# Attention and expert layer: preparation of sequences 1 to 3 and token routing moved into the attention units, PSUM banks regrouped, all units written out

## The chip, the cores and the metric

The kernel runs on one core of one Trainium2 chip. The metric is device time in microseconds (us), the median of several executions. Engines are named as in the profile: PE (TensorE, matrix products), PEld (its weight loads), DVE (VectorE), ACT (ScalarE), POOL (GpSimd), SP (SyncE, which here only issues DMAs; SPq in the rows). PSUM has eight banks, called bank 0 to 7 here, each 128 partitions by 512 float32.

## The reference, cut to what matters

Four sequences of 1024 tokens with 128 features are normalised, and the sum of causal attention (16 heads of 8 features, with rotary embedding), of a mixture of 8 experts with the best 2 for each token, and of the input itself is returned.

```python
def reference(x, Wq, Wk, Wv, Wo, router_w, w1, b1, w2, b2):      # x: (4, 1024, 128)
    xn = layernorm(x)
    q, k, v = (heads_of(xn @ W.T) for W in (Wq, Wk, Wv))           # 16 heads of 8
    q, k = rope(q, k)                                             # v * cos + rotate_half(v) * sin
    scores = where(causal, q @ k.T * 8 ** -0.5, -inf)
    attn = softmax(scores) @ v @ Wo.T
    probs = softmax(xn @ router_w.T)                              # 8 experts
    top_w, top_idx = top_k(probs, 2); top_w /= sum(top_w) + 1e-9
    y = relu(xn @ w1[e].T + b1[e]) @ w2[e].T + b2[e]               # hidden width 512
    return x + attn + sum(top_w * y[top_idx])
```

## The kernel before

**Stages.** A first stage prepares all four sequences (`sequence(b)` on PE, ACT and DVE, `split(b)` on POOL, a loop over b). For one sequence: the normalised rows (L776, into the tile `xn`, which SP copies to `xn_all` by DMA, L333) are transposed on PE (L1066), ACT copies them out of PSUM as `xnT` (L647), and PE makes four projections of 1024 columns (L1074: q, q with swapped features, k, k swapped), each in a pair of PSUM banks. DVE multiplies them by cosines and sines (L786, L793), POOL adds the two (L548), ACT makes a rounded high part (L665, L669), POOL the rest (L551), and SP stores both parts in the DRAM buffer `parts_d` (L340). PE also makes router logits (L1079) and values (L1084), which ACT copies out (L651, L654). Then DVE routes the tokens in small steps that each wait for the one before (L829 to L853 and L1001 to L1030), with counts that PE makes (L1096, L1097).

**Units.** A unit u is four heads of one sequence (16 units, 4 to a sequence). SP loads its queries and keys from `parts_d` into one of four tiles `stack` three units ahead (L356). In each unit there are 12 steps: (c, kb) is a block of 128 keys against up to 512 queries, 512, 384, 256 and 128 wide for the first half of the queries, then 512 five times, 384, 256 and 128. In its step j PE does this, in this order (L1161 to L1181):

```python
for h in range(HG):
    if more(u, ahead):
        score(u + ahead, (r + ahead) % 4, n, h)   # L1142, scores of step j + 2, one head
    if h % 2 and todo:
        score_item(*todo.pop(0))                  # L1118 and mask L1125, an item
...
products(u, r, j)                                 # L1157, probabilities times values of step j
```

`score` writes one of banks 0, 1, 2 in turn; ACT takes the exponential of each out of PSUM (L702), so that the score of a head waits for the exponential of three heads before. `products` accumulates four heads side by side in bank 3. POOL masks the diagonal block (L608).

**Items.** For the row maxima of a later unit PE computes scores a second time, as 20 items to a unit. An item is two heads, up to 2 x 512 columns, in banks 4 and 5 or banks 6 and 7 in turn, with causal masks added by small products (L1125). DVE reduces each with one instruction (`read_item`, L864). After the last item DVE joins the maxima (`split_max`, L872 to L881), PE transposes them (L1132), DVE copies the rows (L892), and SP stores them into the `stack` tile by four DMAs (L374, `stack<-mrow`), for which PE waits before the first score of that unit.

**Order.** The engines' programs are joined by semaphores alone. `all_units` runs units 0 to 3 written out, 4 to 11 as two passes of a loop of four, and 12 to 15 written out. Between units 11 and 12 the experts run: 72 tiles of 128 slots (L1199, L1208, L1217), fed by 64 KB loads (L482). SP issues the reload of the input into `acc` (L479, 2 MB) and the first four tile loads after unit 3. The 64 indirect scatters of rows to the experts' slots (L582) are POOL's in units 0 to 3, after a 4.6 MB zeroing of the slots (L522); the experts' weights (4.1 MB) are one DMA that SP issues in unit 1 (L395). Units 12 to 15 also gather and add the experts' results (L591, L932), and the end projects the heads (L1254).

## Time and profile before

| | |
|---|---|
| median of 3 runs | 819.78 us (819.68 to 823.0) |
| the profiled execution | 819.68 us |
| its span, first to last instruction | 817.8 us |
| mean granted TensorE clock | 0.923 of full speed |
| instructions in the trace | 19208 |
| DMA | 71.40 MB, mean 87 GB/s |

The span is cut in stretches by two marks: the start of unit 0 (its first score, L1142) and the ends of units, each of which is DVE's copy of the second half's heads out of PSUM (L898). Unit 0 starts at 151.5 us, unit 11 ends at 533, the experts take 533 to 675, and the last unit ends at 808. Times of single instructions are from the timeline. A PE instruction's duration includes its way through the array, so that successive ones overlap, and their starts tell the pace.

### The profile page before, as it was taken

To read this page: it belongs to the slowest core of one execution; us is meant where nothing else is said; L and a number is where in the kernel's file an instruction comes from. 1 tells how busy PE (TensorE), PEld (TensorE's weight loads), DVE (VectorE), ACT (ScalarE), POOL (GpSimd) and SP (SyncE) were. 2 spreads that over 40 slices of the span, in tenths; PEclk is the share of its full clock that TensorE was granted. 3 is DMA by queue.
4 is the path that set the end of the run, shared out by engine and by line. 5 is a ranking of instruction groups with operands and counts; after the bars stand their busy time and mean duration, and the time that the engine had idled before them with its cause. 6 is when DMAs were issued, how large, how long until landed. Compare 5 with 4: busy or idle time off the path is not lost.

```text
span 817.8 us, 19208 instructions
## 1 busy us (share of the span) xinstructions
PE 700.6 (86%) x5654; PEld 417.3 (51%) x5654; DVE 576.7 (71%) x977; ACT 448.5 (55%) x1089; POOL 258.8 (32%) x305
## 2 busy tenths in 40 slices
PE   1887427689699999999879999999999998989897
PEld 1455323434344444435334444489999993444344
DVE  5454279688577797788657797766666668999434
ACT  3722010266465676676546676666666666667541
POOL 3344240266557612112102112100000006677731
PEclk9988655599979999999979999999999999999689
DMA  8045969415642463233130332212222225111724
GB/s 232 28 136 137 192 144 250 58 48 86 250 87 65 75 160 56 29 61 52 17 61 18 48 61 36 29 52 68 68 67 67 67 61 97 45 49 47 174 74 139
DMA packets 60744, 71.40 MB, mean 87 GB/s; under 512 B 9791, under 2 KB 47903, under 8 KB 60475
## 3 DMA queue, kind: packets, MB, share of 16 engines
q1 hardware_dynamic: 56588, 62.18, 33.8%
q0 software_dynamic: 4096, 8.40, 3.7%
q8 instruction: 41, 0.67, 0.3%
q14 instruction: 19, 0.15, 0.1%
HBM read 41.11 MB, written 26.67 MB: 83 GB/s over the span
## 4 chain that ended last, share of the span: by engine, by line
PE 55%; DVE 7%; ACT 6%; issue 3%; DMA 2%; POOL 0%; SPq 0%; ACTq 0%; DVEq 0%; POOLq 0%
PE bank L1142 15%; PE bank L1157 14%; PE bank L1199 8%; PE bank L1217 8%; ACT probs L702 5%; DVE mx L864 5%; PE bank L1118 5%; PE bank L1125 2%; DMA stack<-mrow 1%; PE bank L1208 1%; DMA k_high<-slots_out_d,slot 1%; PE bank L1240 1%; DVE xn_all L932 1%; PE bank L1254 1%; PE bank L1132 0%
## 5 line engine op out<-in xcount | busy, mean ns | idle before, releaser
L702 ACT ACTIVATE probs<-bank 128x512 f32<-128x512 f32 (+3 forms) x768 | 318.5, 493 | 237.6 <-PE bank L1142 234.4
L864 DVE TENSOR_REDUCE mx<-bank 128x2 f32<-128x1024 f32 (+3 forms) x320 | 344.2, 1114 | 81.6 <-PE bank L1125 70.9
L1142 PE MATMUL bank<-stack 64*128 64x512 f32 (+3 forms) x768 | 239.2, 440 | 43.3 <-ACT probs L702 21.9
L1142 PEld LDWEIGHTS bank<-stack 64*128 64x128 f32 x768 | 108.9, 191 | 222.1 <-ACT probs L702 160.9
L608 POOL TENSOR_SCALAR_AFFINE_SELECT probs<-probs 128x512 f32<-128x512 f32 x128 | 81.7, 640 | 441.2 <-ACT probs L702 291.9
L1118 PE MATMUL bank<-stack 64*128 64x512 f32 (+3 forms) x768 | 178.1, 404 | 5.2 <-DVE mx L864 4.9
L1157 PE MATMUL bank<-probs,vst 128*32 128x512 f32 (+3 forms) x1536 | 169.2, 514 | 1.9 <-POOL probs L608 1.8
L1118 PEld LDWEIGHTS bank<-stack 64*128 64x128 f32 x768 | 88.3, 199 | 13.0 <-DVE mx L864 12.2
L1199 PE MATMUL bank<-tiles_s,staged 128*128 128x128 f32 x576 | 77.7, 278 | 0.8 <-ACT tiles_s L707 0.8
L1125 PE MATMUL bank<-masks_b 64*128 64x128 bf16 (+1 forms) x1024 | 77.8, 219 | 0.0
L1217 PE MATMUL bank<-staged,q_high 128*128 128x128 f32 x576 | 76.3, 275 | 0.5 <-DVE k_high L965 0.5
L1199 PEld LDWEIGHTS bank<-tiles_s,staged 128*128 128x128 f32 x576 | 70.0, 192 | 2.1 <-ACT tiles_s L707 1.2
L1217 PEld LDWEIGHTS bank<-staged,q_high 128*128 128x128 f32 x576 | 70.0, 192 | 0.8 <-issue 0.6
L591 POOL DMA_INDIRECT k_high<-slots_out_d,slot x64 | 61.9, 968 | 22.2 <-issue 11.8
L717 ACT COPY staged<-early 128x516 f32 x72 | 44.8, 622 | 43.0 <-DVE q_high L974 38.9
L582 POOL DMA_INDIRECT slots_in_d<-xn_all,slot x64 | 62.0, 969 | 17.0 <-issue 16.5
L974 DVE TENSOR_SCALAR q_high<-bank,staged 128x128 f32<-128x128 f32 x144 | 43.9, 346 | 20.6 <-PE bank L1199 18.0
L1157 PEld LDWEIGHTS bank<-probs,vst 128*32 128x32 f32 x1536 | 30.9, 109 | 40.8 <-ACT probs L702 16.3
L1125 PEld LDWEIGHTS bank<-masks_b 64*128 64x128 bf16 x1024 | 39.3, 101 | 23.4 <-issue 15.6
L728 ACT ACTIVATE q_high<-bank,staged 128x128 f32<-128x128 f32 x144 | 44.8, 361 | 1.1 <-PE bank L1217 1.1
L1074 PE MATMUL bank<-xnT,w_proj 128*128 128x512 f32 x64 | 32.5, 667 | 11.3 <-ACT xnT L647 11.3
L965 DVE COPY k_high<-bank 128x128 f32<-128x128 f32 x72 | 21.0, 291 | 27.4 <-PE bank L1217 27.4
(116 smaller groups left out, 435.1 us busy)
## 6 DMA issues: line engine op xcount, KB each, us to landing
stack<-parts_d SPq DMA_DIRECT2D x96, 128.0 KB
slots_in_d<-probs SPq DMA_DIRECT2D x1, 4608.0 KB, 20.6
tiles_s<-slots_in_d SPq DMA_DIRECT2D x72, 64.0 KB, 1.8
slots_out_d<-k_high SPq DMA_DIRECT2D x72, 64.0 KB, 1.5
early<-in_w_experts SPq DMA_DIRECT2D x1, 4112.0 KB, 19.8
parts_d<-early SPq DMA_DIRECT2D x8, 512.0 KB, 5.1
stack<-parts_d SPq DMA_DIRECT2D x64, 64.0 KB
heads_d<-xnT SPq DMA_DIRECT2D x124, 18.0 KB
```

The lines of the kernel that those rows point to most:

```text
L582: pool.indirect_dma_start(out=slots_in_d, out_offset=bass.IndirectOffsetOnAxis(ap=slot[:, k2, t:t + 1], axis=0), in_=xn_all[:, t, :], in_o ...
L591: pool.indirect_dma_start(out=got[n % GOT], out_offset=None, in_=slots_out_d, in_offset=bass.IndirectOffsetOnAxis(ap=slot[:, k2, t:t + 1], ...
L608: pool.affine_select(out=t, in_=t, compare_op=ALU.is_ge, fill=0.0, base=0, pattern=[[0, HG], [1, P]], channel_multiplier=-1).then_inc(s["d ...
L702: nc.scalar.activation(probs[n % 3][:, h, q0:HALF], st_of(at)[:, 0:HALF - q0], ACT.Exp, scale=SCALE).then_inc(s["probs_made"], 1)
L717: nc.scalar.copy(w_s[r % 2][:, 0:F + FC], early[:, bass.ds(e * WIDE, F + FC)]).then_inc(s["w1_staged"], 1)
L864: v.tensor_reduce(to, src.rearrange("p g (a k) -> p g a k", k=w), AX_X, ALU.max, negate=True).then_inc(s["scores_read"], 1)
L1118: last = mm(at[:, col:col + w], qstk[r][g][:, hp, qb * P:(qb + 1) * P], kstk[r][g][:, hp, c * HALF:c * HALF + w], start=True, stop=not dia ...
L1125: last = mm(at[:, col:col + P - k * HALF_P], pick_b[k][rows, :], hide_b[k][rows, :], start=False, stop=k == 1)
L1142: mm(st_of(at)[:, 0:HALF - q0], kstk[r][g][:, hp, kb * P:(kb + 1) * P], qstk[r][g][:, hp, c * HALF + q0:(c + 1) * HALF], start=True, stop=True
L1157: last = mm(pv[32 * h:32 * h + 32, q0:HALF], vst[r % 2][:, kb, h, :], probs[n % 3][:, h, q0:HALF], start=kb == 0, stop=kb == 4 * c + 3)
L1199: last = mm(at[:, col:col + P], w_s[r % 2][:, f * P:(f + 1) * P], xtT[r % 2], start=True, stop=True)
L1217: last = mm(pv[:, 0:C], hid[r % 2][:, f * P:(f + 1) * P], w_s[r % 2][:, F + FC + f * C:F + FC + (f + 1) * C], start=f == 0, stop=f == FC - 1)
```

## The change

- **Sequences.** Only sequence 0 is prepared ahead of unit 0. Pieces of the others ("guests": transposes T, half projections Q, QS, K, KS of 512 columns, values with logits V) go through bank 7, one at a time. Those of sequence 1 stand around unit 0's items, those of sequences 2 and 3 at given steps of units 0 to 4, after the step's products. ACT copies each out of PSUM in the midst of its exponentials; POOL does the cosine and sine products that DVE did.
- **Banks and items.** Items use banks 4 and 5 for two heads ("pair") and bank 6 for one head ("one"), alternating, 12 of each to a unit, all 512 columns wide. The 16 maxima of 128-column blocks are joined by three small reductions.
- **Order in a step.** Two scores, an item, half of the products where the step is wide, two scores, the other items, the rest of the products.
- **Routing** on DVE is cut up over the steps of units 5 and 6, scatters move to units 7 to 10, the slots' zeroing to six DMAs in units 1 to 6, the weights to four in units 6 to 9.
- **Between units 11 and 12** SP now issues the 2 MB reload of `acc`, waits until the heads of unit 11 are stored, and then issues the first tile loads.
- All units are written out. `xn_all` is written directly by DVE, without SP's DMA. The copies of the heads (L898) stay on DVE.

```diff
-    with eng.Fori(1, B - 1) as b:            # all_units: on every engine but ACT, which looped over single units
-        for r in range(G):
-            unit(b * G + r, r)
+            for u in range(LAST):
+                unit(u)
+            experts()
+            for u in range(LAST, UNITS):
+                unit(u)
...
+    wide = [([(7, 0, 4)], 28), ([(6, 0, 4)], 15), ([(5, 0, 4)], 22), ([(4, 0, 4)], 10), ([(7, 4, 4)], 29),
+            ([(3, 0, 4)], 24)]
+    mixed = [([(0, 0, 1), (2, 0, 3)], 3), ([(4, 4, 1), (6, 4, 3)], 11), ([(1, 0, 2), (5, 4, 2)], 18)]
+    pairs = [(hp, None, m, True) for m in mixed for hp in range(PAIRS)] + [(0, None, w, False) for w in wide]
+    ones = [(1, g, w, False) for w in wide for g in range(2)]
+    return [item for both in zip(pairs, ones) for item in both]
...
+def guest_places(pieces):
+    for b in range(2, B):
+        u, k = 2 * (b - 2), pieces.index((b, "T", 0))
+        at = [(u, j) for j in range(8, 12)] + [(u + 1, j) for j in (0, 1, 8, 9, 10, 11)] + [(u + 2, j) for j in range(3)]
...
-        FIRST, TURN = 8, 7
-        TILES_OF_STEP = [2, 2, 2, 1, 2, 2, 2, 0, 2, 2, 2, 1]
-        TILES_OF_STEP_0 = [2, 3, 3, 2, 3, 3, 2, 0, 0, 0, 0, 0]
+        TURN = 6
+        ITEMS_OF_STEP = [1, 1, 3, 2, 3, 2, 2, 2, 2, 1, 3, 2]
+        AT_START = 4
+        ITEMS_OF_STEP_0 = [3, 3, 4, 3, 4, 3]
...
+        SCATTERS = {u: [1, 0, 0, 10, 2, 1, 0, 2] for u in range(7, 11)}
...
# SP, unit(u)
+                    for written in parts_written:
+                        sp.wait_ge(written, 16 * PARTS * ((u + 3) // G + 1))
+                    load_queries(u + 3)
+                    load_keys(u + 3)
+                if u in ZERO_UNITS:
+                    zero_slots(u)
                 store_heads(u, 0)
+                if u in WEIGHT_UNITS:
+                    load_weights(u)
+                if u + 1 < UNITS:
+                    store_max_rows(u + 1)
+                if u in (1, 3):
+                    keep_parts((u + 3) // 2, 0)
+                if u in (2, 4):
+                    keep_parts((u + 2) // 2, 1)
# SP, between units 11 and 12 (before: ahead of unit 4, without the wait)
             def before_tiles():
                 load_acc()
+                for c in range(2):
+                    sp.wait_ge(heads_stored[c], 64 * LAST)
                 for j in range(4):
                     load_tile(j, j)
# SP, the first stage
+            keep_parts(0, 0)
+            sp.wait_ge(s["stack_cleared"], len(stacks))
+            load_ones()
+            load_queries(0)
+            keep_parts(0, 1)
+            sp.wait_ge(parts_written[1], 16 * PARTS)
+            load_keys(0)
+            for u in range(1, 3):
+                load_queries(u)
+                load_keys(u)
+            keep_parts(1, 0)
+            store_max_rows(0)
+            keep_parts(1, 1)
# POOL, after step 3 of units 1 and 3 (queries), 2 and 4 (keys)
+            def turn_half(b, kind, i):
+                pool.wait_ge(s["guest_read"], piece(b, kind + "S", i) + 1)
+                k.done(pool.tensor_tensor(t[:, h], t[:, h], cos_s[:, h], ALU.mult))
+                step(pool.tensor_tensor(r[:, h], r[:, h], sin_s[:, h], ALU.mult))
+                pool.tensor_tensor(r[:, h], r[:, h], t[:, h], ALU.add).then_inc(s["roped"], 1)
# ACT
+                nc.scalar.copy(to[:, i * HALF:(i + 1) * HALF], guest).then_inc(s["guest_read"], 1)
...
+                        if h == 1:
+                            place = divmod(u * NS + n - 3, NS)
+                            if place in GUEST_AT and GUEST_AT[place] < COUNTS:
+                                read_guest(GUEST_AT[place])
# DVE
+                    if u == 5:
+                        choose(j)
+                    if u == 6:
+                        place_tokens(j)
# PE
+            def make_guest(at):
+                if at:
+                    pe.wait_ge(s["guest_read"], at)
...
+                    last = mm(guest, w_proj[w], xnT[:, i * HALF:(i + 1) * HALF], start=True, stop=True)
...
+            def in_two(n):
+                c, kb, q0 = STEPS[n]
+                return kb > 0 and HALF - q0 > 2 * P
# PE, unit(u), step j
+                    for h in range(2):
+                        if scored:
+                            score(u + ahead, n, h)
+                    for item in items[:first_items]:
                         score_item(*item)
+                    if middle > q0:
+                        products(u, j, q0, middle)
+                    for h in range(2, HG):
+                        if scored:
+                            score(u + ahead, n, h)
...
+                    for item in items[first_items:]:
+                        score_item(*item)
+                    products(u, j, middle, HALF)
+                    if (u, j) in GUEST_AT:
+                        make_guest(GUEST_AT[u, j])
# PE, the start
+            for at in range(piece(1, "K", 0)):
+                make_guest(at)
+            following = list(range(piece(1, "K", 0), piece(2, "T", 0)))
             for n in range(NI):
+                score_item(0, n)
+                if n % 2 and following:
+                    make_guest(following.pop(0))
```

## Rows read from the trace of the kernel before

**Rows 1.** The page, its first part: busy time of the engines.
```profile
PE 700.6 (86%) x5654; PEld 417.3 (51%) x5654; DVE 576.7 (71%) x977; ACT 448.5 (55%) x1089; POOL 258.8 (32%) x305
```

**Rows 2.** Windows: length; busy PE, PEld, DVE, ACT, POOL; clock, DMA, GB/s.
```profile
151.50:192.00 40.50, 36.73 (x311) 18.98 (x311) 29.40 (x35) 23.74 (x56) 23.63 (x28) 0.90 0.17 42
192.00:229.00 37.00, 30.15 (x259) 14.49 (x258) 24.79 (x29) 20.12 (x49) 21.91 (x27) 0.90 0.66 181
...
318.85:348.04 29.19, 27.94 (x259) 13.10 (x260) 23.86 (x29) 19.85 (x49) 5.44 (x9) 1.00 0.31 45
...
406.46:445.01 38.55, 30.77 (x259) 14.46 (x260) 24.14 (x28) 20.03 (x49) 5.44 (x9) 0.87 0.21 36
687.00:729.00 42.00, 37.78 (x319) 16.71 (x320) 40.59 (x70) 26.85 (x63) 29.78 (x35) 1.00 0.22 54
```

**Rows 3.** Timeline of the first stage: start, us, engine, instruction, [idle before <-releaser].
```profile
17.17 1.64 DVE L759 BATCH_NORM_STATS2 staged<-early 128x6 f32<-128x128 f32 x8 [3.25 <-DMA early<-in_x]
18.71 9.45 PE L1074 MATMUL bank<-xnT,w_proj 128*128 128x512 f32 x16 [5.62 <-ACT xnT L647]
21.95 10.60 ACT L673 CAST stack<-probs 128x4096 fp32r<-128x4096 f32 x3
...
27.40 2.37 POOL L548 TENSOR_TENSOR early<-early 128x1024 f32<-128x1024 f32 x1 [14.07 <-DVE early L793]
55.90 7.13 PE L1074 MATMUL bank<-xnT,w_proj 128*128 128x512 f32 x16 [1.10 <-ACT xnT L647]
66.49 6.65 SPq L347 DMA_DIRECT2D stack<-probs  x8
...
93.36 1.22 DVE L793 TENSOR_TENSOR early<-bank,tabs 128x1024 f32<-128x1024 f32 x1 [14.38 <-DMA parts_d<-early]
```

**Rows 4.** Timeline: unit 0's items and its first score.
```profile
121.49 19.94 DVE L864 TENSOR_REDUCE mx<-bank 128x4 f32<-128x1024 f32 x18 [0.59 <-PE bank L1125]
...
151.49 1.19 PE L1142 MATMUL bank<-stack 64*128 64x512 f32 x3 [6.79 <-DVE tiles_s L1030]
```

**Rows 5.** Timeline of one 512-wide step of unit 6.
```profile
362.57 0.50 PE L1142 MATMUL bank<-stack 64*128 64x512 f32 x2
...
363.10 2.07 ACT L702 ACTIVATE probs<-bank 128x512 f32<-128x512 f32 x4 [0.77 <-PE bank L1142]
363.75 0.49 PE L1142 MATMUL bank<-stack 64*128 64x512 f32 x1 [0.22 <-ACT probs L702]
363.83 0.63 PE L1118 MATMUL bank<-stack 64*128 64x512 f32 x2
364.40 1.06 PE L1157 MATMUL bank<-probs,vst 128*32 128x512 f32 x8
365.39 0.62 PE L1142 MATMUL bank<-stack 64*128 64x384 f32 x3
```

**Rows 6.** Groups by shape, 242 to 400 us: busy, mean ns, idle before.
```profile
L864 DVE TENSOR_REDUCE mx<-bank 128x2 f32<-128x1024 f32 x66 | 77.9, 1222 | 6.9 <-PE bank L1118 4.4 <-PE bank L1125 2.1
L864 DVE TENSOR_REDUCE mx<-bank 128x4 f32<-128x512 f32 x12 | 8.3, 693 | 8.9 <-PE bank L1125 8.9
```

**Rows 7.** Windows: length, DVE busy, clock, DMA, GB/s; the two stretches of the routing.
```profile
98.40:117.60 19.20, 14.43 (x23) 0.59 0.50 128
142.95:151.40 8.45, 7.73 (x23) 0.50 0.59 81
```

**Rows 8.** The chain of waits in unit 1.
```profile
213.81 8.73 DMA stack<-mrow
```

**Rows 9.** DMA issues: KB each, median us to landing.
```profile
early<-in_w_experts SPq DMA_DIRECT2D x1, 4112.0 KB, 19.8
...
parts_d<-k_high SPq DMA_DIRECT2D x4, 512.0 KB, 4.1
...
xn_all<-in_x SPq DMA_DIRECT2D x1, 0.5 KB, 8.8
```

**Rows 10.** Timeline: the first transpose of the experts.
```profile
533.48 0.30 PE L1208 MATMUL bank<-const_s,tiles_s 128*128 128x128 f32 x1 [0.86 <-issue]
```

More of the change, by code:

```diff
@@ L737, in experts @@
                 all_tiles(act, tile)
-            act.wait_ge(s["slots_zeroed"], 16)
-            unit(0)
-            with act.Fori(1, LAST) as u:
+            for u in range(LAST):
                 unit(u)
@@ L746, in _ @@
             unit(LAST, LEAD)
-            with act.Fori(LAST + 1, UNITS) as u:
+            for u in range(LAST + 1, UNITS):
                 unit(u)
@@ L834, in _, with best @@
-            step(v.tensor_tensor(m1, m1, wide(r_s[:, 0, :]), ALU.mult))
-            for n, one in enumerate((one1, one2)):
+            flat = "p t e -> p (t e)"
+            et = "p (e t) -> p e t"
+            total, upto, place, _ = rt2
+            place = place.rearrange("p (t e) -> p t e", e=E)
+            earlier = guest[:, 0:NT * E].rearrange("p (t e) -> p t e", e=E)
+            inblock = guest[:, NT * E:2 * NT * E].rearrange("p (t e) -> p e t", e=E)
+            def best(n):
                 step(v.reduce_max(share[:, n, :], m1, AX_X))
@@ L1035, in _ @@
+            for u in range(LAST):
+                unit(u)
+            experts()
+            for u in range(LAST, UNITS):
+                unit(u)
             for c, n in ((0, H), (1, H - HG)):
@@ L1103, in _ @@
[L1103 to L1119 removed]
+            pe.wait_ge(s["w_loaded"], 16)
@@ new lines, in score_item @@
+            def score_item(u, n):
+                hp, g, (runs, _), _ = ITEMS[n]
+                if g is None:
+                    at, halves_of, made = u * NP + n // 2, (0, 1), "pair_made"
+                    if at:
+                        pe.wait_ge(s["pair_read"], at)
+                    banks = [two[:, 0, :], two[:, 1, :]]
+                else:
+                    at, halves_of, made = u * NO + n // 2, (g,), "one_made"
+                    if at:
+                        pe.wait_ge(s["one_read"], at)
+                    banks = [one, one]
+                col = 0
+                for qb, kb, blocks in runs:
+                    w = blocks * P
+                    diagonal = kb + blocks - 1 == qb
+                    for i in halves_of:
+                        last = mm(banks[i][:, col:col + w], qstk[u % 4][i][:, hp, qb * P:(qb + 1) * P],
+                                  kstk[u % 4][i][:, hp, kb * P:kb * P + w], start=True, stop=not diagonal)
@@ L1170, in unit @@
-                    for h in range(HG):
-                        if more(u, ahead):
-                            score(u + ahead, (r + ahead) % 4, n, h)
-                        if h % 2 and todo:
-                            score_item(*todo.pop(0))
-                    for item in todo:
-                        score_item(*item)
-                    if j == TURN and more(u, 1):
-                        turn_max(u + 1, (r + 1) % 4)
-                    products(u, r, j)
-                    if isinstance(u, int) and (u, j) in PROJECTS:
-                        project(PROJECTS[u, j])
```

953 lines of the change are left out of this document (503 added, 450 removed).

## The prediction

> **What bounds the kernel now.** I read the page first: no engine is full over the whole span, PE comes closest with 86% [rows 1]. The share is a mean over unlike stages, so I cut the span at the start of unit 0, the ends of units, and the experts, and asked for windows. Four things are to be seen.
>
> First, 151.5 us pass before unit 0's first score [rows 4]. In them the engines wait for each other in a ring: in the last sequence DVE's sine product stood 14.38 us until a DMA had stored the parts of the sequence before [rows 3]. Second, an undisturbed unit takes 29.2 us at full clock with DVE 23.9 and ACT 19.9 us busy [rows 2]. PE reads 27.9 us, but that counts the way through the array. The step itself shows the limit [rows 5]: the first two scores start at 362.57, the exponentials at 363.10, and the fourth score only at 363.75, when the first exponential is over; an item, products from 364.40, next step at 365.39. That is a ring of PE and ACT of 2.82 us, in which ACT works 2.07. Third, some units are longer: unit 0 with 40.5, unit 1 with 37.0, where PE waits 8.73 us for the maxima rows behind the experts' weights [rows 8], and unit 8 with 38.6, where the loop turns, 9.4 over the usual [rows 2]. Fourth, after the experts DVE is the bound, 40.6 of 42 us [rows 2].
>
> **Term A, start of unit 0.** The work of sequences 1 to 3 and the routing leave this stage; a chain for sequence 0 is left. DVE still reaches the third sequence's statistics at 17.2, since they wait for the same input loads [rows 3], then makes three products and sums of 1.22 us for the queries (about 23), the last statistics, the rest of the split (26.6), and the same three for the keys (30.3). ACT makes the keys' high part, then its last clearing of a stack at 10.60 / 3 = 3.5 us [rows 3]: 35. SP waits for that before the eight `ones` DMAs of 6.65 us [rows 3]: 41.6. Loads of queries, the keys' store and its landing of 4.1 us [rows 9], and the load of keys follow in one queue: about 55, where 3 us for the last landing is my estimate. PE's guests meanwhile run from 36, nine of 1.3 to 2.5 us, to about 52, so SP's queue decides. Then 24 items: DVE did 18 of about 1024 columns in 19.94 us, 1.11 each [rows 4]; twelve of those and twelve of about 0.65 are 21.1 us. Seven guests stand between them. A half projection is 2 of 16 records in 7.13 us, 0.89 us, at the higher clock and twice that at the lower [rows 3]; at the low one seven pairs of items with a guest take some 3.2 us and five without it 1.9, together 32. I take 27, between, since PE was at the low clock in all of the item stretch before but has denser work now: 82. Joining, transposing and storing the maxima add 6: **88**. Bounds 80 (high clock, quick loads) and 100. Against 151.5 that is -63.5.
>
> **Term B, unit 0.** It took 40.5, partly at the low clock [rows 2]. The same number of maxima is asked of DVE, four guests come in, some steps are better ordered: **39**, bounds 34 and 44, -1.5.
>
> **Term C, an ordinary unit.** Columns reduced stay the same, in 24 instructions instead of 20: 12 x 1.222 + 12 x 0.693 = 23.0 us against 14 x 1.222, 4 of 768 columns at some 0.96, and 2 x 0.693, 22.3 [rows 6]. With three joins for one DVE goes from 23.9 to 25.0 us. In a wide step the half products now stand where PE waited. Item to products took 0.57 us (363.83 to 364.40), products 0.99 [rows 5]. The new step is two scores 0.33, an item 0.36, half products 0.57, two scores 0.33, an item 0.36, half products 0.57: 2.52 instead of 2.82. The fourth score comes at about 1.26, behind the first exponential at 1.18, so the wait is gone; ACT's 2.07 fits. Six of twelve steps are split, five of them full: -1.7, so 27.5. DVE is late next: it has 2.8 us of work in steps with three items and the join in step 5, and at 25.0 of 27.5 it will hold PE up now and then. I take **28.0**, bounds 26.5 and 31.
>
> On this the Trainium skill speaks against the change: "TensorE: Matmul & The Clock Gate", section "The mechanism", says that a weight load overlaps running products only where the row groups differ. Scores use 64 rows and products all 128, so each split adds two changes that cannot overlap. My 0.57 us per half already holds one such change; by the rule alone, with a further load for each, the unit would gain nothing.
>
> **Term D, units 1 to 4.** Sequences 2 and 3 bring 26 guests: per sequence 2 transposes (0.6 us), 8 half projections (0.89 and 0.1 of change) and 3 value pieces (0.8, by their 128-column products), 11.6 us of PE (the projection from [rows 3], the others estimated from it by their columns). They stand at the end of steps on the same ring, so I count all of it as path but the 3 us of unit 0: 4 x 28 + 20 = **132**, bounds 120 and 142. ACT's reads of about half a us each and POOL's rotations (sixteen 512-wide operations for two tensors at 2.37 / 2 us [rows 3], between steps 3 and 8, which are about 12 us apart, 9.5 us to a unit) are beside this; without that cover a late POOL would hold the diagonal mask of step 8. Units 1 to 4 took 127.1 before, with the 7.8 us that unit 1 lost; that goes, as the weights now come in four DMAs of a quarter of 19.8 us [rows 9] issued some 8 us ahead of the rows. +5.
>
> **Term E, units 5 and 6.** The routing is 46 DVE instructions, 14.43 + 7.73 us [rows 7]. Three operations of the first stretch ran 2 us long beside POOL instead of 0.42; without that 9.3 + 7.7, and 0.04 between instructions, is 18.8 us. DVE becomes the bound: 2 x 25.0 + 18.8 + 1 = **70**, bounds 64 and 75, against 58.4: +11.5.
>
> **Term F, units 7 to 11.** 5 x 28.0 = **140** against 146 + 9.4 of the loop's turn: -15.5.
>
> **Term G, the start of the experts.** Before, the first transpose followed 0.8 us after unit 11's last copy, since the tiles had been loaded hundreds of us earlier [rows 10]. Now SP stores heads (1.4 us), issues the 2 MB reload, which landed after 8.8 us [rows 9], waits for the stores, and only then issues tile loads. They stand behind the reload in the same queue, and that a queue serves in order is what the 8.73 us of the maxima rows behind the weights show [rows 8]. So the first tile comes about 12 us after the copy: +11.5, all engines idle. PE will come out of that at the low clock: +3. **+14.5**, bounds 3 and 18.
>
> **Term H, experts, units 12 to 15 and end.** Code and data are the same, 817.8 - 532.7 = 285.1. DVE gets 1.1 us more in three units where it is the bound [rows 2], PE a little back in the last: **+2**.
>
> **Sum.** 88 + 39 + 132 + 70 + 140 = 469 to the end of unit 11, before 532.7. With 14.5 + 285.1 + 2: a span of 770.6. The profiled execution was 1.9 above its span, and the median of the runs 0.1 above that execution: **772.5 us**, I say 772. The scatters in units 7 to 10 and the zeroing I cost at nothing: POOL has 16 x 1.3 us more in a unit where it was busy 5.4 of 29.2, and such units ran undisturbed before. The row copies of `xn` that SP no longer makes lie in Term A.
>
> **The rivals.**
>
> *Single banks slow the units.* With one bank pair and one single bank PE may refill only while DVE reads the other. DVE's 0.69 us on a single bank is shorter than PE's item with masks and the wait to see it, and PE changes between 64 and 128 rows more often, the page's rule above. Units of 30.5 instead of 28: 9 x 2.5 + 1.5 = +24, **796 us**. For: DVE's 25.0 us in 28. Against: its idle before items is small (6.9 us in 66) [rows 6]. Chance 0.2.
>
> *Better cover.* Guests vanish in ACT's and PE's waits, the clock is high in the item stretch, DVE sets 26.5 a unit: A -8, B -3, units -13, guests -5: **743 us**. For: ACT idles 0.77 us before each step's exponentials [rows 5]. Chance 0.2.
>
> *The gap before the experts is hidden.* If tile loads interleave with the reload, G is 4: **762 us**. Against: rows 8. Chance 0.1.
>
> *Slower than before: written-out code starves for instructions.* The turn of the loop cost 9.4 us [rows 2], seen as PE waiting for nothing in the profile. Units 4 to 11 are now eight units of fresh code; were each to pay this, the time is 772 + 75 = **847**; it decides from 5.9 us a unit. Against: units 0 to 3 and 12 to 15 were already written out, and DVE is 97% busy in them [rows 2]. The Trainium skill, "Runtime: NRT & Kernel Launch", section "Instruction fetch mechanics", says that straight code is fetched ahead and a taken branch stalls; the trace agrees with both. Chance 0.03.
>
> **How the numbers follow.** The forecast has 0.47, its own range 758 to 786. The range from 744 to 800 takes in the rivals at 743 (half), 762 and 796, and leaves out under 2 in 10. A measurement of this kernel tells about 0.5% (4 us) from no change. Faster by more: 0.95, same 0.01, slower 0.04.
>
> **What would show it.** First score of unit 0 at 80 to 100; head copies of units 9 to 11 28 us apart, the fourth score of a wide step without a wait for an exponential; units 5 and 6 near 35 with DVE above 95%; a gap of 12 us before the first transpose of the experts, ended by a DMA; no wait of 8 us for `stack<-mrow`. I would be wrong above all if DVE and PE lock in the items (units over 30) or if the first stage ends outside 80 to 100.

## The result

| | before | after |
|---|---|---|
| median of the runs | 821.24 us (10 runs) | 854.15 us (10 runs) |
| profiled execution, its span | 819.68, 817.8 us | 854.06, 852.3 us |
| mean granted TensorE clock | 0.923 | 0.887 |

The ratio of after to before is 1.037, with a 95% interval from 1.033 to 1.041: slower by 3.7%, where 772 us (0.94) was forecast with a chance of 0.95 for faster. Ratios here leave out executions over 1.5% above the fastest of their kernel, so that they differ a little from those of the medians; the traces of e8 and e14 below are of such longer executions.

The page of the changed kernel, its first part, answers to [rows 1]:

```profile
PE 758.8 (89%) x6358; PEld 434.8 (51%) x6358; DVE 569.5 (67%) x1065; ACT 468.4 (55%) x1137; POOL 282.0 (33%) x340
```

TensorE is busy 58 us more than before, VectorE 7 less. Windows from the start of unit 0 show where, with the columns of [rows 2]: the item stretch ahead of unit 0, unit 0, units 1 to 4, units 5 and 6, unit 7, units 8 to 11, the experts with the first half of unit 12, and last one unit of the steady stretch.

```profile
55.87:94.80 38.93, 33.23 (x164) 17.46 (x165) 25.09 (x35) 6.19 (x14) 14.62 (x12) 0.59 0.35 72
94.80:148.80 54.00, 51.05 (x378) 25.23 (x377) 32.89 (x44) 25.69 (x59) 6.11 (x11) 0.70 0.18 42
148.80:300.40 151.60, 143.04 (x1295) 67.40 (x1294) 102.33 (x137) 95.59 (x231) 62.55 (x69) 1.00 0.35 83
300.40:375.50 75.10, 69.89 (x618) 32.41 (x615) 64.79 (x112) 41.32 (x98) 14.26 (x21) 0.86 0.32 72
375.50:413.50 38.00, 36.26 (x309) 16.92 (x305) 25.15 (x37) 20.53 (x48) 20.89 (x25) 0.78 0.38 90
413.50:542.90 129.40, 119.04 (x1216) 57.07 (x1214) 97.97 (x137) 81.69 (x191) 65.84 (x81) 1.00 0.34 81
542.90:711.60 168.70, 154.10 (x1297) 145.79 (x1297) 100.46 (x298) 100.47 (x304) 9.53 (x12) 0.92 0.28 78
478.10:510.50 32.40, 30.02 (x309) 14.47 (x306) 24.53 (x35) 20.43 (x49) 19.93 (x25) 1.00 0.32 70
```

The first stage did shrink: unit 0 begins at 94.8 us, 57 earlier than before. But the units are longer, all but unit 8, which had the turn of the loop before, and unit 15. A steady one takes 32.4 us at full clock against 29.2 in [rows 2], with VectorE at 24.5 and ScalarE at 20.4, both far from full. Term by term, in us:

| term | forecast | measured | off by |
|---|---|---|---|
| A, start of unit 0 | 88 | 94.8 | +6.8 |
| B, unit 0 | 39 | 54.0 | +15.0 |
| D, units 1 to 4 | 132 | 151.6 | +19.6 |
| E, units 5 and 6 | 70 | 75.1 | +5.1 |
| F, units 7 to 11 | 140 | 167.4 | +27.4 |
| G and H, experts to the end | 301.6 | 309.4 | +7.8 |

These add up to 81.7, the whole of the error in the span (852.3 - 770.6).

What fills the steady unit is seen in the timeline of unit 10 (478.1 to 510.5 us): start, us, engine, instruction, [idle before <-releaser]. Shown are the copy of the heads and the products that wait for it; an item of one head between scores and products; in step 4 VectorE's reductions and an item that waits for one; and in step 6 VectorE's joins, behind which TensorE transposes the maxima:

```profile
478.11 0.68 DVE L1056 COPY tiles_s<-bank 128x512 f32<-128x512 f32 x1
478.89 1.07 PE L1292 MATMUL bank<-probs,vst 128*32 128x512 f32 x8 [0.49 <-DVE tiles_s L1056]
...
480.05 0.44 PE L1248 MATMUL bank<-stack 64*128 64x512 f32 x1
...
480.43 0.53 PE L1292 MATMUL bank<-probs,vst 128*32 128x192 f32 x8
...
488.43 2.44 DVE L1017 TENSOR_REDUCE mx<-bank 128x1 f32<-128x512 f32 x3
...
489.17 0.49 PE L1248 MATMUL bank<-stack 64*128 64x512 f32 x1 [0.16 <-DVE mx L1017]
...
494.35 0.74 PE L1272 MATMUL bank<-stack 64*128 64x512 f32 x2
494.42 0.26 DVE L1040 TENSOR_TENSOR mneg<-const_s,mneg 128x16 fp32r<-128x16 f32 x2
495.02 0.33 PE L1263 MATMUL bank<-const_s,mneg 128*128 128x128 f32 x1
```

The waits of that unit, summed: engine, line and what it waited for, total us, times, longest.

```profile
PEld bank L1272 <- ACT probs L787: 6.9, 16, 0.9
...
PEld bank L1248 <- DVE mx L1017: 2.0, 5, 0.5
```

The loads of an item's weights wait 2.0 us in a unit for VectorE to empty the bank (L1017 is now `read_item`). The steady unit before (463.0 to 492.2 us) has no such row; the loads of its scores wait 10.5 us for ScalarE instead, the ring that the prediction saw:

```profile
PEld bank L1142 <- ACT probs L702: 10.5, 19, 0.8
```

The gap ahead of the experts is as forecast, and answers to [rows 10]:

```profile
542.88 0.68 DVE L1056 COPY tiles_s<-bank 128x512 f32<-128x512 f32 x1
...
545.23 0.84 SPq L534 DMA_DIRECT2D xn_all<-in_x  x1
546.17 8.53 SPq L537 DMA_DIRECT2D tiles_s<-slots_in_d  x5
...
553.90 0.45 PE L1347 MATMUL bank<-const_s,tiles_s 128*128 128x128 f32 x1 [11.96 <-DMA tiles_s<-slots_in_d]
```

### The profile page after: what moved, and what is told of

The parts are those of the page before. It is cut to its first block, busy times and chain, and to the rows that moved or that the text cites. A ratio compares the mean times of both kernels' runs of the same rounds, so it can differ in the third digit from the quotient of the medians.

```text
span 852.3 us, 18800 instructions
## 1 busy us (share of the span) xinstructions
PE 758.8 (89%) x6358; PEld 434.8 (51%) x6358; DVE 569.5 (67%) x1065; ACT 468.4 (55%) x1137; POOL 282.0 (33%) x340
## 4 chain that ended last, share of the span: by engine, by line
PE 47%; DVE 11%; issue 4%; ACT 2%; DMA 1%; POOL 1%; DVEq 0%; SPq 0%; POOLq 0%; ACTq 0%
PE bank L1292 11%; PE bank L1272 9%; PE bank L1338 8%; PE bank L1356 8%; DVE mx L1017 7%; PE bank L1248 6%; ACT probs L787 2%; PE bank L1255 2%; DVE tiles_s L1056 1%; PE bank L1347 1%; DMA tiles_s<-slots_in_d 1%; DVE xn_all L1094 1%; PE bank L1382 1%; PE bank L1399 1%; POOL k_high L653 0%
## 5 line engine op out<-in xcount | busy, mean ns | idle before, releaser
L787 ACT ACTIVATE probs<-bank 128x512 f32<-128x512 f32 (+3 forms) x768 | 328.3, 493 | 263.6 <-PE bank L1272 261.7
L1017 DVE TENSOR_REDUCE mx<-bank 128x1 f32<-128x512 f32 (+2 forms) x384 | 355.9, 954 | 164.4 <-PE bank L1255 99.7
L1272 PE MATMUL bank<-stack 64*128 64x512 f32 (+3 forms) x768 | 217.7, 464 | 17.9 <-ACT probs L787 15.8
L1248 PE MATMUL bank<-stack 64*128 64x512 f32 (+3 forms) x768 | 212.5, 431 | 17.8 <-DVE mx L1017 11.5
L1292 PE MATMUL bank<-probs,vst 128*32 128x256 f32 (+3 forms) x2304 | 199.5, 421 | 8.4 <-POOL probs L670 3.6
L1272 PEld LDWEIGHTS bank<-stack 64*128 64x128 f32 x768 | 98.1, 199 | 183.4 <-ACT probs L787 113.0
L1248 PEld LDWEIGHTS bank<-stack 64*128 64x128 f32 x768 | 106.9, 206 | 49.4 <-DVE mx L1017 36.5
L1255 PE MATMUL bank<-masks_b 64*128 64x64 bf16 (+1 forms) x1024 | 88.0, 221 | 0.0
L1292 PEld LDWEIGHTS bank<-probs,vst 128*32 128x32 f32 x2304 | 47.2, 111 | 63.1 <-issue 31.9
L1226 PE MATMUL bank<-xnT,w_all 128*128 128x512 f32 x48 | 34.6, 810 | 2.7 <-ACT early L744 2.0
```

The source lines that it names most:

```text
L787: nc.scalar.activation(probs[n % 3][:, h, q0:HALF], st_of(at)[:, 0:HALF - q0], ACT.Exp, scale=SCALE).then_inc(s["probs_made"], 1)
L1017: v.tensor_reduce(m, src, AX_X, ALU.max, negate=True).then_inc(s[read], 1)
L1248: last = mm(banks[i][:, col:col + w], qstk[u % 4][i][:, hp, qb * P:(qb + 1) * P], kstk[u % 4][i][:, hp, kb * P:kb * P + w], start=True, st ...
L1255: last = mm(banks[i][:, to:col + w], pick_b[k][rows, :], hide_b[k][rows, :], start=False, stop=k == 1)
L1272: mm(st_of(at)[:, 0:HALF - q0], kstk[u % 4][g][:, hp, kb * P:(kb + 1) * P], qstk[u % 4][g][:, hp, c * HALF + q0:(c + 1) * HALF], start=Tru ...
L1292: last = mm(pv[32 * h:32 * h + 32, begin:end], vst[u % 2][:, kb, h, :], probs[n % 3][:, h, begin:end], start=kb == 0, stop=kb == 4 * c + 3)
```

## The experiments

Ratios are to the kernel before, timed on the same chip in the same session; the change itself stands at 1.037. "Unit" is the length of units 8 to 11, from one copy of the heads of the second half to the next. Lengths of steps are the distances between the first scores of successive steps.

### The split of the products

In the changed kernel, products in one piece (e1_whole_products):

```diff
 def in_two(n):
-    return kb > 0 and HALF - q0 > 2 * P
+    return False
```

> The changed kernel with each step's products in one piece again, everything else as changed. Theory 1 (the split costs: each wide step changes twice more between the 64-row scores and the 128-row products): units 8 to 11 fall from 32.4 us to about 30.5, and the whole by about 16 x 1.9 = 30 us, from 854 to about 824. Theory 2 (the split saves as predicted, some 1.7 us a unit, and the added time comes from the items' places and banks): units rise to about 34 and the whole to about 880. Theory 3 (the split does nothing, since VectorE's items set these steps): units stay at 32.4 and the whole within 4 us of 854.

Unit 32.5 us instead of 32.4, ratio 1.041 (1.034 to 1.048). In the changed kernel the split gives 0.1 us a unit, neither the 1.7 of the prediction nor a loss. So it isn't the split that makes the kernel slower.

In the kernel before, the split alone (e2_before_split):

```diff
                     for h in range(HG):
                         ...
+                        if h == 1 and middle > q0:
+                            products(u, r, j, q0, middle)
...
-                    products(u, r, j)
+                    products(u, r, j, middle, HALF)
```

> The kernel before with the order of the change in its wide steps alone: two scores, an item, half of the products, two scores, the other items, the other half. Theory 1 (split costs): units rise from 29.2 to about 31, the whole from 821 to about 845. Theory 2 (split saves): units fall to 27.5 and the whole to about 797. Theory 3 (does nothing): 29.2, within 4 us of 821.

Unit 28.9 instead of 29.2, ratio 0.988 (0.981 to 0.996). But the median of all ten executions is 822.6 us against 822.4, so the whole isn't shown to be faster; the unit is. Steps 5 and 6 (the row in [rows 5] is such a step) fall from 2.84 to 2.46 us, a little more than the 0.3 forecast. But step 8 doesn't change, steps 1 and 7 rise by 0.1 and step 9 by 0.3. The timeline tells what sets these apart: among the six split steps only 5 and 6 make scores 512 columns wide, over which ScalarE takes longest. In steps 1, 7, 8 and 9 the scores are of 128, 384, 256 and 128 columns. In step 8:

```profile
482.92 0.38 PE L1142 MATMUL bank<-stack 64*128 64x256 f32 x2
483.34 0.66 ACT L702 ACTIVATE probs<-bank 128x256 f32<-128x256 f32 x2 [0.88 <-PE bank L1142]
```

Summed from one start of a TensorE instruction to the next, scores and items with the waits between them fall from 19.5 to 18.4 us in a unit, and products rise from 9.39 to 10.24 (144 records for 96): three quarters of what the waits gave is paid back at once.

By the Trainium skill ("TensorE: Matmul & The Clock Gate", section "The mechanism") a weight load overlaps running products only where the row groups differ, and by that rule the split would gain nothing. Measured is a gain of 0.3 and 0.1 us: the rule came closer than my 1.7.

### Items, places and banks

Items spread over the steps (e5_items_spread):

```diff
-ITEMS_OF_STEP = [1, 1, 3, 2, 3, 2, 2, 2, 2, 1, 3, 2]
+ITEMS_OF_STEP = [2, 2, 2, 1, 3, 2, 2, 3, 2, 2, 2, 1]
```

> The changed kernel with its 24 items placed over the 12 steps as [2,2,2,1,3,2,2,3,2,2,2,1] instead of [1,1,3,2,3,2,2,2,2,1,3,2], so that no three items stand ahead of the steps in which VectorE copies the heads (3 and 11). Theory 1 (VectorE runs behind where items crowd, and the products of steps 4 and 0 wait for its copies): step 4 falls from 3.75 to about 3.2 and steps 11, 0 together from 5.07 to 4.4, units from 32.4 to about 30.5, the whole by about 25 us. Theory 2 (each item costs TensorE the same wherever it stands, because the banks are refilled late): units stay within 0.5 of 32.4.

Unit 31.5, ratio 1.017 (1.008 to 1.026). Step 4 fell from 3.75 to 3.33 and steps 11 and 0 together from 5.07 to 4.14, as theory 1 has it, but step 7, which got a third item, rose from 2.97 to 3.90. Its three items are two of two heads and one of one head between them, and the second pair waits until VectorE has emptied the only pair of banks. The unit's 0.9 us are half of the forecast gain. In units 1 to 4, which hold the guests, the same spread brought nothing: 39.0, 38.4, 38.8 and 36.1 us, where the changed kernel has 38.6, 38.2, 38.6 and 36.3, at a clock of 1.00 in both.

The transpose of the maxima behind the items in step 6 (e6_turn_after_items; items `[2, 2, 2, 1, 3, 2, 1, 3, 3, 2, 2, 1]`, `turn_max` moved from the midst of step 6 to just before its products):

> As the run before (items spread), and in step 6 the transpose of the maxima stands behind the step's only item, just ahead of the products, instead of in the midst of the scores: items [2,2,2,1,3,2,1,3,3,2,2,1]. Theory (step 6 is long, 3.53 us, because TensorE waits there for VectorE's joined maxima): step 6 falls to about 2.8 and the unit by a further 0.7 against the run before. Rival (the wait only moves behind the products, since ScalarE's bank ring needs them): within 0.2 of the run before.

Unit 32.0, ratio 1.043 (1.034 to 1.052). Step 6 fell from 3.52 to 3.01, most of the way to 2.8, but the item taken from it made step 8 3.91 us long, now the step with two pairs. And the whole became 2.5% slower than the run before though its unit is only 0.5 longer. The windows of the second part of unit 0, in which both runs execute as many instructions, show the largest piece of it, first e5, then this run:

```profile
123.20:152.30 29.10, 27.06 (x251) 13.07 (x248) 19.41 (x29) 14.78 (x34) 3.18 (x5) 0.88 0.02 5
```

```profile
123.20:164.50 41.30, 40.15 (x251) 18.89 (x248) 19.42 (x29) 14.87 (x34) 3.17 (x5) 0.52 0.01 3
```

The column before the DMA share is the granted clock. At 0.52 instead of 0.88 the same 251 instructions took 12.2 us more, of the 33.3 by which the two spans differ.

A second bank for single heads (e7_two_single_banks), from unit 9's items on:

```diff
+def single(u, at):
+    return bank[:, 6 + (at % 2 if u >= 9 else 0), :]
...
-pe.wait_ge(s["one_read"], at)
+pe.wait_ge(s["one_read"], at - (u >= 9))
```

> The changed kernel, where single-head items from unit 9's on alternate between bank 6 and bank 7, which no guest uses any more; the places of items are unchanged. Theory 1 (one single bank and one pair make TensorE wait for VectorE to empty it): the steady units 8 to 10 fall from 32.4 to 30 or less. Theory 2 (the places of the items, that is VectorE's backlog, set the unit; banks do not): 32.4 within 0.5.

Unit 31.8, ratio 1.038 (1.029 to 1.048). Only step 4 changed, 3.75 to 3.18. Neither theory: the one bank for single heads costs 0.6, the rest is elsewhere.

The two heads of a block made together (e9_heads_paired), from unit 9's items on:

```diff
+if u >= 9:
+    if g:
+        return
+    halves_of = (0, 1)
...
-banks = [one, one]
+banks = [one, guest if u >= 9 else one]
```

> The changed kernel, where for units from 9 on the two single-head items of one block are made by TensorE together, at the place of the first, into banks 6 and 7, so that their products alternate between the two halves of the rows as in an item of two heads; VectorE reads them one by one at their old places. Theory 1 (a single-head item takes TensorE as long as one of two heads, 0.32 or 0.43 us, so that six are paid in excess): the steady units fall by 6 x 0.37 = 2.2 us, from 32.4 to about 30.2. Theory 2 (VectorE's backlog and the banks set the pace, not TensorE's work): 32.4 within 0.5.

Unit 31.9, ratio 1.044 (1.034 to 1.053). TensorE's part of theory 1 is right. In step 1 of a unit an item now has two heads, 2 x 512 columns, and from its start to the products behind it take 0.38 us:

```profile
479.28 0.45 PE L1252 MATMUL bank<-stack 64*128 64x512 f32 x2
479.66 0.53 PE L1296 MATMUL bank<-probs,vst 128*32 128x192 f32 x8
```

In the changed kernel the item of one head at that place takes 0.38 us too (480.05 to 480.43 above). A head on half of the rows costs TensorE what two heads on both halves cost. Summed over the unit, items with masks fell from 12.5 to 9.6 us. But scores with their waits rose from 9.4 to 11.8, and the unit fell by 0.5 only: steps 5, 7 and 11 became shorter, 0 and 10 longer by 0.2 each, and the longest ones, 4 and 6, stayed at 3.75 and 3.5. TensorE's saved work doesn't shorten those.

So each of these edits alone moved the unit by less than 1 us. The next run undid the regrouping as a whole (e12_two_pairs_late): from unit 9's items on, 18 items of two heads, all 512 wide, in banks 4, 5 and 6, 7 in turn, and with other places in the steps. The split of the products and the order in a step stay as changed.

```diff
+TWO_HEADS = ([(hp, None, m, True) for m in mixed for hp in range(PAIRS)]
+             + [(hp, None, w, False) for w in wide for hp in range(PAIRS)])
+plan_2 = plan_items([2, 2, 2, 1, 2, 2, 0, 2, 2, 1, 1, 1], TURN)
...
+if g is None and u >= NEW and n % 2:
+    at, halves_of, made = ob(u) + n // 2, (0, 1), "one_made"
+    pe.wait_ge(s["one_read"], at)
+    banks = [one, guest]
```

> The changed kernel, where the items of units from 9 on are 18 of two heads, all 512 columns wide, that alternate between the pairs of banks 4, 5 and 6, 7, placed [2,2,2,1,2,2,0,2,2,1,1,1]; before unit 9, and in all else, as changed. Theory 1 (the single-head items and the one pair of banks together cost what the unit is over): units 9 to 11 fall from 32.4 to 29.0 or less, since the split now works too, and the whole by some 10 us. Theory 2 (something else of the change, such as the written-out code, the order in a step or POOL's scatters, holds the unit): 31 or more.

Unit 29.15, ratio 1.002 (0.998 to 1.007). Theory 1: written-out code, POOL's scatters, the order in a step and the split are all still there, and the unit is back at its old length. The steady unit, and its waits:

```profile
463.20:492.40 29.20, 28.11 (x310) 13.72 (x306) 24.11 (x29) 20.25 (x50) 20.95 (x25) 1.00 0.35 80
```

```profile
PEld bank L1301 <- ACT probs L809: 8.9, 21, 0.8
```

TensorE executes as many instructions as in the changed kernel's unit (310 and 309), VectorE 29 instead of 35. The row of loads that wait for VectorE's reductions is gone, and the wait for ScalarE is the longest again. Items with masks take 8.9 us instead of 12.5, products 10.2 as in the changed kernel. The run doesn't part the single heads from the banks and the places.

The whole won 35.8 us of span against the changed kernel, where 10 were forecast: 12.9 in units 8 to 11, 1.4 in unit 7, 14.6 behind unit 11, 4.8 ahead of unit 0 and 2.1 in units 0 to 6, where nothing was edited. Of the 14.6 us 10.2 are in unit 12, which has the new items, but was also granted another clock. Its second half, first in the changed kernel, then here:

```profile
711.64:737.30 25.66, 24.15 (x242) 11.74 (x238) 21.31 (x40) 14.60 (x34) 14.40 (x17) 0.88 0.14 36
```

```profile
685.98:706.05 20.07, 19.66 (x237) 9.96 (x237) 18.65 (x35) 14.06 (x33) 15.76 (x19) 1.00 0.21 54
```

What of the 10.2 us is the items' and what the clock's is not shown.

### The gap ahead of the experts

The reload of 2 MB at the start of unit 11 (e3_reload_early):

```diff
 def unit(u):                    # SP
+    if u == LAST - 1:
+        load_acc()
...
 def before_tiles():
-    load_acc()
```

> The changed kernel with the 2 MB reload of the input issued by SP at the start of unit 11, behind the last scatters, instead of between units 11 and 12. If the tile loads wait behind the reload (8.8 us), the first transpose of the experts comes 3 to 5 us after the last copy of heads of unit 11 instead of 11.0, and the whole falls by 7 to 9 us. If the wait for the stores of the heads and the tile loads' own landing make the gap, it stays at 9 us or more and the whole falls by under 2.

Ratio 1.028 (1.022 to 1.035), 846.7 us, 7 under the changed kernel. The copy of unit 11's heads starts at 539.27, and the first transpose follows 5.3 us later:

```profile
539.98 1.35 SPq L415 DMA_DIRECT2D heads_d<-tiles_s  x4
542.54 2.82 SPq L539 DMA_DIRECT2D tiles_s<-slots_in_d  x5
...
544.55 0.45 PE L1348 MATMUL bank<-const_s,tiles_s 128*128 128x128 f32 x1 [6.22 <-DMA tiles_s<-slots_in_d]
```

Of 11.0 us 5.7 were the reload; the rest is the wait for the stores of the heads and the tiles' own landing. In the profiled execution the 5.7 us were lost again, though: from unit 11's end to the end it took 309.2 us, the changed kernel 309.4, with unit 14 at 39.0 us and a clock of 0.63 instead of 32.4 and 0.83. So the gap's part is shown in the gap; the fall of the whole by 7 us doesn't confirm it.

### Written-out code and the weights

In the kernel before, units 4 to 11 written out and the weights in four DMAs (e4_before_straight):

```diff
-    with eng.Fori(1, B - 1) as b:
-        for r in range(G):
-            unit(b * G + r, r)
+    for u in range(G, LAST):
+        unit(u, u % G)
...
-    sp.dma_start(early[:], w_experts).then_inc(s["experts_loaded"], 16)       # unit 1
+    cols = slice((u - 1) * 2 * WIDE, u * 2 * WIDE)                            # units 1 to 4
+    sp.dma_start(early[:, cols], w_experts[:, cols]).then_inc(s["experts_loaded"], 16)
```

> The kernel before with units 4 to 11 written out on SP, POOL, VectorE and TensorE (ScalarE's program keeps its loop), and the experts' weights in four DMAs of a quarter in units 1 to 4 instead of one in unit 1. Theory (the turn of the loop cost 9.4 us and the maxima rows behind the weights 7.8): unit 8 falls from 38.6 to 29.2, unit 1 from 37.0 to about 29.5, and the whole by 17 us, to about 804. Rival (the same time is lost elsewhere, since unit 8's wait came from something other than the branch): unit 8 stays over 35, the whole at 813.

Ratio 0.982 (0.977 to 0.988), 805.7 us against 822.4. Unit 8 takes 29.2 instead of 38.6 and unit 1 29.9 instead of 37.0. Both parts of the change that this takes up are worth about what was forecast, and straight code isn't starved: units 4 to 10 run at 29.2 us each.

The same with the split in steps 5 and 6 alone, `return n in (5, 6)` (e11_before_tuned):

> The kernel before with units 4 to 11 written out and the weights in four DMAs, as in the run before_straight (805.7 us), and the split of the products in steps 5 and 6 alone, the only two that became shorter in the run before_split (each by 0.38 us, while steps 1 and 9 became longer). If the steps add up: units of 28.5 us instead of 29.2, the whole at 796, 3% under the kernel before. If ScalarE or VectorE takes back what TensorE gains: 29.2 and 805.

Ratio 0.984 (0.978 to 0.990), 805.9 us: no better. Steps 5 and 6 fell to 2.46, but step 7, which ends with the transpose of the maxima, rose from 2.65 to 3.10. The unit is 28.9.

### The clock

Products that nobody needs, ahead of the items (e8_fillers_at_start) and also between them (e10_fillers_in_items):

```diff
+def keep_warm(n):
+    for _ in range(n):
+        mm(pv[:, 0:NMASK], ones_b[:], masks_b[:], start=True, stop=True)
...
+keep_warm(20)                       # e8: ahead of the guests
 for at in range(piece(1, "K", 0)):
     make_guest(at)
+    keep_warm(12 if at == 0 else 2)
+keep_warm(8)
...
 score_item(0, n)
+keep_warm(2)                        # e10 only
```

> The changed kernel with products that compute nothing needed (128x128 by 448 columns, bfloat16, into bank 3) on TensorE while it waits between 23 and 56 us: 20 before the first guest, 12 after it, 2 after each later one, 8 before the first item. Theory 1 (the low clock of 25 to 73 us comes from TensorE's idle time before the items, and it then stays high while it is busy): first item at 56 as before, item stretch 38.9 us falls to about 26, unit 0 from 54 to about 42, the whole by 20 to 25 us. Theory 2 (the clock is granted low for what the item stretch itself does: weight loads and products of 128 to 512 columns on half of the rows): item stretch and unit 0 stay within 2 us, the whole within 3 us.

> As the run with fillers at the start, and in the item stretch before unit 0 two more such products (128x128 by 448 columns, bfloat16, 128 rows) behind each of its 24 items. Theory 1 (the clock is low there because products on 64 rows do not count as the 128-row ones do): the granted clock of the stretch from 56 us on rises to 1.00, items run at twice the pace and VectorE sets it, first score of unit 0 at about 88 us instead of 98. Theory 2 (nothing of this lifts the clock): it stays at 0.50 and the fillers cost 24 x 2 x 0.37 = 18 us at most, first score of unit 0 at 105 or later.

Ratios 1.036 (1.029 to 1.043) and 1.045 (1.038 to 1.052). Windows of the item stretch, first of e8, then of e10:

```profile
40.00:50.00 10.00, 8.81 (x31) 3.70 (x31) 0.00 (x0) 3.39 (x6) 3.56 (x4) 0.91 0.70 180
...
66.00:76.00 10.00, 10.00 (x45) 5.37 (x44) 4.94 (x6) 2.77 (x6) 2.91 (x3) 0.50 0.17 45
```

```profile
66.00:76.00 10.00, 10.00 (x68) 5.21 (x67) 6.71 (x8) 2.77 (x6) 3.75 (x4) 1.00 0.22 54
```

In e8 the fillers did lift the clock to its upper level before the items (0.91 at 40 to 50 us). But TensorE then stood idle for 5.06 us, until a DMA (`stack<-parts_d`) let the first item start at 56.45, and in that idle stretch the clock fell to 0.50, 1.2 GHz, before any item came:

```profile
51.50:55.30 3.80, 0.00 (x0) 0.00 (x0) 0.00 (x0) 0.00 (x0) 2.70 (x3) 1.00 1.10 126
55.50:56.40 0.90, 0.00 (x0) 0.00 (x0) 0.00 (x0) 0.00 (x0) 0.00 (x0) 0.50 0.89 114
```

The same happened in e10, which came back to 1.00 within the items. So the fall isn't the items' doing. What the two runs do tell apart is what follows: with items and guests alone the clock stayed at 0.50, though TensorE was busy for all of the window from 66 to 76, and with two 128-row products behind each item it was 1.00. Theory 1 of e8 was not put to the test as meant, since the idle time before the first item was not filled. The stretch ends at 98.4 us in e8 and at 94.7 in e10, where the changed kernel has 94.8: against the changed kernel the fillers cost what the clock gives.

The same in unit 0 (e14_fillers_in_unit_0), three behind the products of each of its first seven steps, into bank 7:

> As the run with fillers among the items of the start, and three more such products behind the products of each of the first seven steps of unit 0, into bank 7. Theory 1 (unit 0 takes 54 us because the clock is low in it until 127 us): the granted clock of unit 0 rises over 0.9 and it falls to 42 us or less. Theory 2 (its 20 items in six steps and VectorE's 32.9 us set it): the clock rises and it stays over 48. Theory 3 (128-row bfloat16 products do not lift the clock here): clock under 0.75 and unit 0 longer by up to 8 us.

Ratio 1.028 (1.018 to 1.038). The clock of unit 0 rose from 0.70 to about 0.83, less than theory 1 asked, and the unit stayed at 54.2 us, from first score to last copy. 6.4 us of that are the 21 fillers themselves. So I estimate the rise from 0.70 to 0.83 at about 6 of the 15 us by which unit 0 missed its forecast. What the way from 0.83 to 1.00 would give no run shows, so how the other 9 us are shared between the clock and the 20 items in six steps stays open.

### All of it together

The two-head items from unit 9 on, the items spread before that, and the early reload (e13_mended):

> As the run before, with the earlier units' items spread as in the run items_spread and the 2 MB reload at the start of unit 11. By the single steps: units 1 to 8 0.9 us shorter each, units 9 to 11 at 29, the start of the experts 6 us earlier, units 12 to 15 shorter by up to 1 each: 854 - 7 - 10 - 6 - 3 = 828 us, still above the kernel before. If the low clock returns at other places: up to 840.

Ratio 0.996 (0.992 to 0.999), 817.5 us, 10 us better than forecast. The single steps did not add up as written: units 1 to 4 were no shorter for the spread (39.0, 39.7, 38.7 and 37.5 us), and the two-head items alone (e12) had already given about 29 us where 10 were counted. With half of its items still as changed, the mended change is just under the kernel before, and 1.3% behind that kernel with its loop written out.

## Why the prediction was wrong

**Term C is the step that failed, and its 28.0 went into D and F as well.** The true unit is 32.4, and nine units at 4.4 us too little are 39.6 of the 81.7 us. Two sizes in it were wrong.

The split was put at -1.7, as 0.3 for each of six split steps, "five of them full". It is worth -0.3 in the kernel before and -0.1 in the changed one (e2, e1). The 0.3 itself was right, 0.38 was measured. But four of the split steps are full, not five, since the split leaves out the first block of each half; and of these only steps 5 and 6 also make 512-wide scores, and so have the wait that I read in [rows 5]. The others had nothing to gain and paid for smaller pieces, 0.9 us more in products over the unit. I had multiplied one step's reading by the number of split steps.

The regrouping was put at VectorE's 1.1 us more beside other work, +0.5 in the unit, and costs 3.25 us (e12: 32.4 against 29.15). I asked whether VectorE had room, and it had, 24.5 in 32.4. I didn't ask what a one-head item costs TensorE: as much as two heads (e9), twelve times a unit, by my estimate 6 x 0.38 = 2.3 us too many. That term I had put at nothing. And two-head items had one pair of banks instead of two. Each edit alone gave 0.5 to 0.9. My reading is that several paths end close together: TensorE's excess work, the ring of a pair (made, reduced in 1.22 us, made again) and VectorE's copies of the heads behind crowded items. The rows of unit 10 show waits for ScalarE, for an item's bank and for a copy of the heads next to each other (6.9, 2.0 and 0.5 us), but no run took out two of the paths at a time. So how the 3.25 us are shared is not shown; that they belong to the items with their banks and places is (e12).

The rival "Single banks slow the units" had this mechanism in part, with 30.5 us a unit and 796 us: right in kind, too small, and at 0.2 too unlikely. The bound of 31 on the unit was too tight as well. The other rivals are refuted: "Better cover" by every unit, the hidden gap by the 11.0 us, starved code by the run with straight code (e4). That the time came near that rival's 847 is chance: it has another cause.

**Term A** (+6.8). The first item came at 55.9, as forecast. The items then took 2.3 us for two at the low clock where I had 1.9, and 3.85 with a guest where I had 3.2. I had also counted on a clock between the two levels; it was 0.59 in the stretch. That a half projection takes twice 0.89 us at the low clock stands in none of [rows 3]; measured were 2.0 us (57.68 to 59.68).

**Term B** (+15.0). The first six steps of unit 0 took 31 us with 20 items, 22 before with 16. I estimate about 6 us for a part of the clock's loss (e14); the rest is the clock's or the items', most crowded here, and no run parts them. I had costed the same number of maxima at nothing.

**Term D** (+19.6). 4 x 32.4 = 129.6 leave 22.0 for the guests and what they displace; forecast were 20. The miss is the unit's.

**Term E** (+5.1). VectorE was not the bound that I made it, 64.8 of 75.1; unit 6 alone took 41.1 us, at a clock of 0.75.

**Term F** (+27.4). 5 x 4.4 = 22.0 is the unit's, 5.4 the clock in unit 7 (0.78): in e1, whose steady unit is as long as the changed kernel's, unit 7 ran at 1.00 and took 32.5 us.

```profile
381.50:414.00 32.50, 29.37 (x261) 13.65 (x257) 24.82 (x36) 20.04 (x48) 20.74 (x25) 1.00 0.43 105
```

**Terms G and H.** G's mechanism was right, its size less so. The gap grew by 10.2 us (0.8 to 11.0) where I had 11.5, and e3 showed its cause. Behind it TensorE did run at the low clock, and before it had not: first the changed kernel, then the kernel before.

```profile
553.90:560.00 6.10, 5.39 (x22) 4.70 (x23) 1.57 (x5) 3.29 (x9) 0.00 (x0) 0.50 0.04 11
```

```profile
533.50:540.00 6.50, 5.73 (x47) 5.30 (x48) 3.42 (x11) 4.65 (x15) 0.00 (x0) 1.00 0.13 34
```

But from the first transpose to unit 12's first score it took only 1.1 us more, where I had 3. So G is 11.3 instead of 14.5. H, forecast as +2, was +13. Units 12 to 15 have the same items, which the forecast left out, and in unit 12 the clock was 0.51 from 700.6 to 711.6 us; how much is due to each is not shown (e12).

**What stays open.** Why the clock falls where it does. In unit 7 of the changed kernel TensorE was busy for 16.96 of the 17.1 us at the low level, in e6 the clock stayed low through nearly all of unit 0. Moving code moves these stretches, which cost 5 to 12 us each, and of the differences between whole times of single edits (e5, e6) a good part is this. The units at clock 1.00 carry the argument, not the whole times.

## What to carry to other kernels

Before work is regrouped to free a bank, count the price on the engine that sets the pace, here TensorE, and not only on the one that reads: here an item on half of the rows cost as much as one on both. Before the gain read in one step is multiplied, look at each of the other steps for the same wait: of six split steps two had it. Where an edit takes a wait out of a ring, look for the next path in the same step; where several end close together no single fix gives much, and here only the run that undid them together showed the cost. And test the parts of a large change that stand by themselves on the old kernel: writing out the loop and cutting up the weights' load were worth 1.8% without the rest.

## What the runs showed of the hardware

- 64-row products of 512 columns (float32) on one half of the rows took 0.38 us with the change to the products behind them, and so did two of them that alternate between both halves (e9).
- TensorE, busy for all of a window with such items and float32 projections, was granted 1.2 GHz (0.50); with two 128x128 by 448 bfloat16 products behind each item, 2.4 GHz (e8, e10, 66 to 76 us). The fall to 1.2 GHz came before the items, in 5.06 us without a TensorE instruction (e8).
- Making 144 products of the 96 of a unit, with the same columns in all, cost 0.9 us on 9.4 (e2).
